# Layer 0 in one plan over both batches, and the keys and values of layers 1 to 3 computed beside the routing

## What was changed

- Layer 0 is unrolled. Its plan spans four rounds for each stream, and rounds 2 and 3 are batch 1; semaphores count one pass with twice the steps. Both `prep` calls stand ahead of the plan, so vo0 exists twice.
- The keys and values of layers 1 to 3 are computed right behind the matmuls that rank the tokens, ahead of the first expert pass. They use PSUM banks that the ranks leave alone (1, 3 to 7).
- VectorE writes k_all and v_bd ahead of expert pass 0, and quantises the layer 2 weights and builds k_bd between pass 0 and pass 1. k_bd and v_bd move behind the expert weights in SBUF.

The diff, cut to its core (the rest renumbers semaphore counts in the same way):

```diff
-PLAN = {STEPS1: plan(STEPS1, ROUNDS)}
+PLAN = {STEPS1: plan(STEPS1, B * ROUNDS)}
 ...
+        vo0.append(keep("vo0_1", [P, NCH, D]))
 ...
         w_in0 = [keep(f"w_in0{s}", [P, 2, KC, F0]) for s in range(STREAMS)]
         w_out0 = [keep(f"w_out0{s}", [P, FC0, D]) for s in range(STREAMS)]
+        k_bd = keep("k_bd", [P, B, len(LAYERS), KC, 2 * J])
+        v_bd = keep("v_bd", [P, B, NCH, len(LAYERS), SLOTS * VW])
 ...
+        def v_psum(b, k):
+            cols = len(LAYERS) * SLOTS * ATT
+            if k == NCH - 1:
+                return kv_bank(5 + b)[:, KC * B * J:KC * B * J + cols]
+            return kv_bank((1, 3, 4)[k // 3])[:, k % 3 * cols:(k % 3 + 1) * cols]
 ...
                 dve.wait_ge(kq_sb, 11)
+                if b:
+                    dve.wait_ge(prep_ps.sem, prep_ps.at(0, 0, 3 * b))
 ...
-            with dve.Fori(0, B) as b:
-                link.enter(b, DVE_LINKS1)
+            for b in range(B):
                 prep(b)
-                for f, s, r in order(STEPS1, dict(engine=DV, stats1=ln1a, apply1=ln1b, half0=soft0, half1=soft1, norm=normalise,
-                                                  out1=res1, stats2=ln2a, apply2=ln2b, gate_up=gate_up, out2=res2)):
 ...
-                for s in range(STREAMS):
-                    dve.wait_ge(streams[s].xn_stored, 16 * (b * ROUNDS + ROUNDS))
 ...
+            for s in range(STREAMS):
+                dve.wait_ge(streams[s].xn_stored, 16 * B * ROUNDS)
 ...
-            expert_pass(0, True)
-            with dve.Fori(1, PASSES[1]) as i:
-                expert_pass(i, False)
 ...
             last.then_inc(kv_sb, 1)
+            for b in range(B):
+                dve.wait_ge(kv_ps, 2 + b)
+                for n in range(4):
+                    ks = range(3 * n, min(3 * n + 3, NCH))
+                    m = len(ks) * len(LAYERS)
+                    src = v_psum(b, ks[0])
+                    if n < 3:
+                        src = kv_bank((1, 3, 4)[n])[:, 0:m * SLOTS * ATT]
+                    last = nc.vector.tensor_tensor(
+                        v_bd[:, b, ks[0]:ks[-1] + 1].rearrange("p k l (s d) -> p (k l) s d", d=VW)[:, :, :, 0:ATT],
+                        src.rearrange("p (m s d) -> p m s d", s=SLOTS, d=ATT),
+                        rep(slot_mask[:, ks[0]:ks[-1] + 1].rearrange("p k l s -> p (k l) s"), ATT), ALU.mult)
+                last.then_inc(kv_sb, 1)
+            expert_pass(0, True)
 ...
             last.then_inc(kv_sb, 1)
 ...
-            for b in range(B):
-                dve.wait_ge(kv_ps, 2 + b)
-                for n in range(4):
-                    ks = range(3 * n, min(3 * n + 3, NCH))
-                    m = len(ks) * len(LAYERS)
-                    last = nc.vector.tensor_tensor(
-                        v_bd[:, b, ks[0]:ks[-1] + 1].rearrange("p k l (s d) -> p (k l) s d", d=VW)[:, :, :, 0:ATT],
-                        kv_bank(4 * (1 - b) + n)[:, 0:m * SLOTS * ATT].rearrange("p (m s d) -> p m s d", s=SLOTS, d=ATT),
-                        rep(slot_mask[:, ks[0]:ks[-1] + 1].rearrange("p k l s -> p (k l) s"), ATT), ALU.mult)
-                last.then_inc(kv_sb, 1)
 ...
-            dve.wait_ge(gathered, 16 * NT)
-            for tl in range(NT):
-                last = nc.vector.tensor_tensor(x_all[:, tl, :], rows0[tl], x_all[:, tl, :], ALU.add)
-            link(last)
 ...
             last.then_inc(k_built, 1)
+            with dve.Fori(1, PASSES[1]) as i:
+                expert_pass(i, False)
+            dve.wait_ge(gathered, 16 * NT)
+            for tl in range(NT):
+                last = nc.vector.tensor_tensor(x_all[:, tl, :], rows0[tl], x_all[:, tl, :], ALU.add)
+            link(last)
 ...
-            with pe.Fori(0, B) as b:
+            for b in range(B):
                 prep(b)
 ...
+            b = 0
 ...
             ranks(E0, 1)
+            def values_of(b, ks):
+                for k in ks:
+                    at, cols = FIRST[k] * ATT, SLOTS * ATT
+                    for kc in range(KC):
+                        last = mm(v_psum(b, k), ctx_rep[:, kc, b, k * P % J:k * P % J + P], wv2[:, kc, :, at:at + cols],
+                                  start=kc == 0, stop=kc == KC - 1)
+                return last
+            pe.wait_ge(loaded["p2"], 16 * P2_LOADS)
+            pe.wait_ge(rep_ready, 1)
+            for s in range(STREAMS):
+                pe.wait_ge(streams[s].x_new.sem, streams[s].x_new.at(1, 0, 0))
+            for l in LAYERS:
+                for c in range(KC):
+                    for kc in range(KC):
+                        mm(kv_bank(4 + l)[:, c * B * J:(c + 1) * B * J], w2["wk", l][:, kc, c * P:c * P + P],
+                           ctx_all[:, kc].rearrange("p b j -> p (b j)"), start=kc == 0, stop=kc == KC - 1)
+            values_of(0, range(NCH - 1, NCH))
+            values_of(1, range(NCH - 1, NCH)).then_inc(kv_ps, 1)
+            values_of(0, range(NCH - 1)).then_inc(kv_ps, 1)
+            pe.wait_ge(kv_sb, 2)
+            values_of(1, range(NCH - 1)).then_inc(kv_ps, 1)
+            pe.wait_ge(kv_sb, 3)
             pe.wait_ge(routed, 1)
 ...
-            pe.wait_ge(loaded["p2"], 16 * P2_LOADS)
-            pe.wait_ge(rep_ready, 1)
+            pe.wait_ge(kv_sb, 4)
             for s in range(STREAMS):
                 pe.wait_ge(streams[s].x_new.sem, streams[s].x_new.at(2, 0, 0))
 ...
-            for l in LAYERS:
 ...
-            last.then_inc(kv_ps, 1)
-            for b in range(B):
 ...
-                last.then_inc(kv_ps, 1)
-            pe.wait_ge(kv_sb, 3)
             qps = ps[2][:, 0, 0:D].bitcast(BF16).rearrange("p (c n) -> p c n", c=KC)
```

More of the change, by code:

```diff
@@ L84, in plan @@
             for step in steps:
-                if step in ("rel", "band") and (s or r):
+                if step in ("rel", "band") and (s or r % ROUNDS):
                     continue
@@ L105, in plan @@
     return found
-POOL_LINKS1 = 16
-DVE_LINKS1 = 78
 ATT = 16
@@ L362, in build @@
         vT0 = keep("vT0", [P, C0 * 3 * P + 104])
-        vo0 = keep("vo0", [P, NCH, D])
+        vo0 = [keep("vo0_0", [P, NCH, D])]
         diag_f = keep("diag_f", [P, P])
@@ L407, in build @@
         diag = keep("diag", [P, KC, P])
-        x_q = [keep(f"x_q{s}", [P, D], BF16) for s in range(FLOW2)]
-        x_qT = [keep(f"x_qT{s}", [P, D], BF16) for s in range(FLOW2)]
         mask_in = keep("mask_in", [P, NT * J // 4], I32)
@@ L413, in build @@
         moe_start = offset[0]
-        k_bd = keep("k_bd", [P, B, len(LAYERS), KC, 2 * J])
-        v_bd = keep("v_bd", [P, B, NCH, len(LAYERS), SLOTS * VW])
+        x_qT = [keep(f"x_qT{s}", [P, D], BF16) for s in range(FLOW2)]
         for s in range(STREAMS, FLOW2):
@@ L429, in build @@
             scale.append(keep(f"scale{s}", [P, 2]))
+        x_q = [keep(f"x_q{s}", [P, D], BF16) for s in range(FLOW2)]
         assert offset[0] <= phase_start + 4 * (KC * B * (REPS + len(LAYERS)) * J + len(LAYERS) * 2 * KC * D)
@@ L483, in __init__ @@
                 of = list(LANE2.values()).count(s)
-                self.aggr, self.rstd = count("aggr", 4, 0, 6 * of, 0), count("rstd", 4, 0, 2 * of, 0)
-                self.xn, self.xn_stored = count("xn", 4, 0, 6 * of, 0), sem(f"xn_stored{s}")
-                self.xnT_ps, self.xnT = count("xnT_ps", 4, 1, 0, 1), count("xnT", 4, 1, 0, 1)
+                self.aggr, self.rstd = count("aggr", 8, 0, 6 * of, 0), count("rstd", 8, 0, 2 * of, 0)
+                self.xn, self.xn_stored = count("xn", 8, 0, 6 * of, 0), sem(f"xn_stored{s}")
+                self.xnT_ps, self.xnT = count("xnT_ps", 8, 1, 0, 1), count("xnT", 8, 1, 0, 1)
                 if first:
[L489 to L498, removed]
+                    self.q_ps, self.q = count("q_ps", 12, 0, 0, 0), count("q", 12, 0, 0, 0)
+                self.s_ps = count("s_ps", 16, 0, 0, 0)
+                self.p_sub, self.p_exp = count("p_sub", 16, 0, 0, 0), count("p_exp", 8, 0, 3 * of, 0)
+                self.pT_ps, self.pT = count("pT_ps", 12, 0, 0, 0), count("pT", 12, 0, 0, 0)
+                self.o = count("o", 4, 0, 0, 0)
+                self.f_ps, self.f, self.fm = count("f_ps", 4, 1, 0, 2), count("f", 4, 1, 0, 2), count("fm", 4, 1, of, 2)
+                self.y_ps, self.x_new = count("y_ps", 8, 1, 0, 1), count("x_new", 8, 1, 0, 1, start=1)
                 self.in_loaded, self.out_loaded, self.rows_loaded, self.y_out = (
@@ L631, in _ @@
             sp.dma_start(wq0[:], t["Wq0"].rearrange("(c p) n -> p c n", p=P)).then_inc(loaded["rel"], 16)
-            sp.dma_start(vo0[LAST_CH:LAST_CH + 1, NCH - 1, :], t["bo0"]).then_inc(loaded["rest"], 16)
+            sp.dma_start(vo0[0][LAST_CH:LAST_CH + 1, NCH - 1, :], t["bo0"]).then_inc(loaded["rest"], 16)
             sp.wait_ge(kq_ps, 2)
@@ L641, in _ @@
                 sp.dma_start(dst[:], t[src]).then_inc(loaded["shape"], 16)
+            sp.wait_ge(kq_ps, 10)
+            sp.dma_start(vo0[1][LAST_CH:LAST_CH + 1, NCH - 1, :], t["bo0"]).then_inc(loaded["rest"], 16)
             sp.wait_ge(consts, CONSTS)
@@ L646, in _ @@
```

(115 more changed lines are left out.)

23 lines of the change are left out of this document (11 added, 12 removed).

## The computation

```python
def _L0_xattn_ref(x, context, Wq, Wk, Wv, ..., Wo, bo, rel_k, rel_v, alpha, beta):
    q = _heads(x @ Wq)
    k, v = _heads(ctx_t @ Wk), _heads(ctx_t @ Wv)
    sim = jnp.einsum('bihd,bjhd->bhij', q, k) * SCALE
    dist = jnp.clip(jnp.arange(TEXT)[None, :] - jnp.arange(nq)[:, None], -MAXREL, MAXREL) + MAXREL
    sim = sim + jnp.einsum('bihd,ijd->bhij', q, rel_k[dist]) * SCALE
    attn = jax.nn.softmax(sim, axis=-1)
    out = jnp.einsum('bhij,bjhd->bihd', attn, v) + jnp.einsum('bhij,ijd->bihd', attn, rel_v[dist])
    ...
    return out.reshape(b, nq, INNER) @ Wo + bo

def _L0_ffn_ref(...):            # 32 experts, one for each token, and a shared FFN
    shared_out = _swiglu(x, shared_gate_w, shared_up_w, shared_down_w)
    logits = x @ gate_w
    topk_ids = jnp.argmax(logits, axis=-1)
    xs = x * jax.nn.sigmoid(jnp.max(logits, axis=-1))[:, None]
    ...                          # sort by expert, grouped SwiGLU, back in order
    return (shared_out + routed_out).reshape(b, s, h)

# layer l = 1, 2, 3: x = x + xattn_l(layernorm(x), ctx, ctx); x = x + ffn_l(layernorm(x))
# xattn_l has keys ctx @ Wk_l and values ctx @ Wv_l, which don't depend on x
```

## Where the time went without the edit

| what | before |
|---|---|
| median of 3 runs | 1723.74 us (1718.49 to 1730.4) |
| the profiled execution's own time | 1728.34 us |
| its span | 1726.7 us |
| PE busy | 1510.1 us (87%) |
| DVE busy | 713.0 us (41%) |
| ACT busy | 546.5 us (32%) |
| POOL busy | 629.4 us (36%) |
| mean granted TensorE clock | 0.926 |

### Profiler output for the unedited kernel

The page is one execution under the profiler, slowest core; times in us unless marked ns, Lnnn a source line. Parts: engine busy times, 40 slices in busy tenths (PEclk is TensorE's granted clock), DMA queues, the critical chain, the costliest instruction groups (busy, mean ns, idle before and its releaser), DMA issues.

```text
span 1726.7 us, 29452 instructions
## 1 busy us (share of the span) xinstructions
PE 1510.1 (87%) x11160; PEld 1370.5 (79%) x11160; DVE 713.0 (41%) x1436; ACT 546.5 (32%) x997; POOL 629.4 (36%) x999
## 2 busy tenths in 40 slices
PE   6789877993699999959999999989199999999994
PEld 6578855882699999848888888878199999999993
DVE  2458327555122212355777676677511111111113
ACT  3222122120222222126665755524022222222220
POOL 2010100113544444363556455344234444444440
PEclk9789978996799999969999999979599999999997
DMA  9210011005877765200000000000302402042004
GB/s 330 99 49 1 14 54 39 10 13 179 313 260 257 257 199 183 76 18 1 1 10 7 5 4 5 1 1 22 155 19 97 165 24 96 21 165 95 21 15 152
DMA packets 84691, 148.35 MB, mean 86 GB/s; under 512 B 32251, under 2 KB 67520, under 8 KB 77571
## 3 DMA queue, kind: packets, MB, share of 16 engines
q0 software_dynamic: 32256, 98.11, 16.6%
q1 hardware_dynamic: 52354, 49.15, 8.7%
HBM read 237.19 MB, written 32.15 MB: 156 GB/s over the span
## 4 chain that ended last, share of the span: by engine, by line
PE 74%; DVE 11%; DMA 5%; issue 4%; POOL 3%; ACT 2%; DVEq 0%; SPq 0%; POOLq 0%; ACTq 0%
PE banks L2057 17%; PE banks L1770 13%; PE banks L2066 8%; PE banks L1778 6%; PE banks L1937 6%; PE banks L1761 3%; PE banks L1923 3%; PE banks L1897 2%; PE banks L1955 2%; PE banks L1910 2%; PE banks L1986 2%; DVE mx L1205 1%; PE banks L1879 1%; POOL xn L848 1%; PE banks L1975 1%
## 5 line engine op out<-in xcount | busy, mean ns | idle before, releaser
L2057 PE MATMUL banks<-x_inT,w_in 128*128 128x128 f32 x2560 | 293.0, 277 | 0.8 <-DMA w_in<-w_in,load_now 0.7
L2057 PEld LDWEIGHTS banks<-x_inT,w_in 128*128 128x128 f32 x2560 | 289.7, 193 | 2.1 <-DMA w_in<-w_in,load_now 0.9
L1770 PE MATMUL banks<-xnT,w_in 128*128 128x128 f32 x1536 | 175.7, 277 | 0.0
L1770 PEld LDWEIGHTS banks<-xnT,w_in 128*128 128x128 f32 x1536 | 174.0, 193 | 0.4
L1582 DVE TENSOR_TENSOR hid<-banks,act 128x512 f32<-128x512 f32 x80 | 55.4, 692 | 282.7 <-ACT act L1137 282.7
L2066 PE MATMUL banks<-w_out,hid 128*128 128x256 f32 x640 | 141.4, 379 | 0.0
L910 ACT ACTIVATE xnT<-banks 128x256 f32<-128x256 f32 x208 | 74.3, 385 | 197.1 <-PE banks L1661 128.3
L910 ACT ACTIVATE probsT<-banks 128x512 f32<-128x512 f32 (+4 forms) x210 | 99.4, 502 | 106.7 <-PE banks L1725 52.1
L2066 PEld LDWEIGHTS banks<-w_out,hid 128*128 128x128 f32 x640 | 120.1, 190 | 15.5
L848 POOL TENSOR_SCALAR xn<-x_all,mean_var,rstd 128x256 f32<-128x256 f32 x96 | 127.9, 1332 | 10.1
L764 POOL TENSOR_SCALAR rstd<-mean_var 128x1 f32<-128x1 f32 x32 | 7.0, 220 | 315.5 <-DVE mean_var L1170 315.4
(11 more groups left out here) (265 smaller groups left out, 2593.2 us busy)
## 6 DMA issues: line engine op xcount, KB each, us to landing
sorted_dram<-zeros SPq DMA_DIRECT2D x6, 1024.0 KB, 10.2
xn<-sorted_dram SPq DMA_DIRECT2D x48, 128.0 KB, 4.6
y_dram<-qT SPq DMA_DIRECT2D x48, 128.0 KB, 3.0
xn_dram<-xn POOLq DMA_DIRECT2D x32, 128.0 KB, 2.0
rows<-y_dram SPq DMA_DIRECT2D x8, 512.0 KB, 7.3
rel_dram<-rel_q SPq DMA_DIRECT2D x2, 1632.0 KB, 6.2
band_dram<-rel_q SPq DMA_DIRECT2D x2, 1264.0 KB, 4.4
x_all<-x SPq DMA_DIRECT2D x2, 1024.0 KB, 9.6
```

The lines of the kernel that those rows point to most:

```text
L1770: last = mm(ps[s][:, a, f * P:f * P + P], w[:, kc, f * P:f * P + P], xnT[s][:, kc, :], start=kc == 0, stop=kc == KC - 1)
L2057: last = mm(ps[2 * s + 1 - n][:, a, f * BLK:(f + 1) * BLK], w_in3[s][:, a, kc, at:at + P], x_inT[s][:, kc, :], start=kc == 0, stop=kc == K ...
```

## Measured

Change in run time: -0.8%.

The changed kernel takes 1712.76 us (median of 5 runs, 1711.7 to 1717.56) against 1724.47 us before (median of 5, 1718.49 to 1734.65). The ratio is 0.992, with a 95% interval of 0.9891 to 0.9949: 11.7 us faster.

A forecast was written before the change was run, and what follows sets the result against it. TensorE bounds layer 0 once its streams run, but not around the batch boundary. Gains of 9 + 9.5 + 2.5 + 2.4, about 23 us off 1723.7 us, give 1701 us, range 1685 to 1717 us.

The forecast's parts named there:

- The batch boundary: Layer 0, before batch 1's first transpose: one plan closes the gap, batch 1's values move to the start; about 9 us back.
- the 19 us gap: The 19 us before batch 1's first transpose, holding 11.3 us of TensorE work at 0.73, mostly making vo0 behind VectorE copies.
- The stretch behind the relative scores: 44 us after batch 1's relative scores, about 19 us of full-clock capacity lost behind two DRAM trips; 9 to 10 us back.
- The full clock in the relative scores: Relative scores at the batch boundary in layer 0: running them at full clock gives 2 to 3 us.
- Keys and values: 13.3 us of matmuls moved ahead of the experts, ending about when sorted rows land; experts start warm: zero, plus or minus 4 us.
- k_bd: Its building, 2.4 us, leaves the chain before layer 1.
- the four gains that the prediction named: Batch boundary 9 us, stretch after the relative scores 9.5, full clock in the relative scores 2.5, building of k_bd 2.4.
- The way to slower: VectorE and TensorE stand still for whole trips, keys and values delay the first expert pass 15 us: about 1742 us.

## Review

### Why the prediction was right in its direction and half its size

**The main cause.** The kernel became faster because layer 0 no longer drains between its batches. With the plan over both batches alone the kernel took 1712.12 us, as with the whole change (1712.76 us), against about 1725 us before; with the keys and values moved alone it took 1725.88 us, which is no change (ratio 0.9998, 0.9982 to 1.0013). By the trace the stretch from the first transposes of batch 0 to the relative scores of batch 1 went from 188.2 to 171.8 us, and layer 0 ended 13.9 us earlier. The predicted range, 1685 to 1717 us, holds the measured 1712.8 us; of the predicted gain of 23 us, 11.7 us came. It is half because the preparation of batch 1 cost 11.3 us at the start, the hole behind batch 1's relative scores stayed for the most part, and 7.5 us went again in layers 1 to 3, where the clock was half for 62.0 us instead of 40.8 us.

**The batch boundary, forecast 9 us: right in kind, about 5 us.** The prediction set the 19 us gap against a preparation that costs "most of 10 us" at the start. The gap did close, for 16.4 us. The preparation cost 11.3 us, since at the start nothing runs beside it: 3.3 us of VectorE copies ahead of it, then 34 matmuls. Without this preparation the kernel was 9.1 us faster than the changed one, and its first transposes came at 43.55 us and not at 54.23 us. The net is 5.1 us. That stretch, 188.2 us before and 171.8 us after, took 169 to 173 us in four more kernels with the merged plan (the plan alone, the second preparation left out, the trips known to the scheduler, the trips left out), so the gain of some 16 us does not hang on one trace.

**The stretch behind the relative scores, forecast 9 to 10 us: the step that was mis-sized, 6.6 us, and its reason was only a small part.** The prediction said that the trips through DRAM stop the engines, because the plan doesn't know of them. Leaving out the relative terms of batch 1 made the kernel 26.7 us faster (one run). Leaving out only their transfers made it 6.6 us faster; in its trace VectorE's wait of 6.2 us for the trip of the scores is gone, and the band's trip was worth under 1 us. The rest is the arithmetic and its order. TensorE is held for 14 us, while ScalarE copies between the query projection and four small groups of matmuls, and in these 14 us VectorE waits for 13.0 us, as the waits of VectorE between 222 and 280 us in the kernel after show (us in total, times, longest):

```profile
DVE mx L1224 <- ACT probs L982: 13.0, 1, 13.0
DVE probs L1208 <- DMA rel_s<-rel_dram: 6.2, 1, 6.2
```

The prediction named the second line and not the first, which is twice as long. The plan puts an exponential of stream 1 behind ScalarE's copies, so a stream that had nothing to do with the relative terms waited for them, and VectorE with it. Putting the trips into the plan took the second wait away, left the first (12.8 us), and won nothing (1712.76 us): it filled the middle of the layer, and left stream 0, which carries all relative terms, to finish alone at the end with TensorE busy for 16.6 of its last 25 us. No run took the first wait away, so what it costs is not shown: how the 20 us that are left divide between held TensorE, the delayed exponential and 6 us of VectorE for the band was not measured.

**The full clock in the relative scores, forecast 2 to 3 us: 1.2 us.** Their 14.9 us became 13.7 us. They began at the full clock, but it fell to half at 235.1 us, within the third of the four small groups, after 5 us in which TensorE, waiting for ScalarE between the groups, was busy for 2.3 us. In the kernel without the trips the same matmuls kept the full clock to their end; there the last group took 0.97 us and not 1.74 us, and the whole 12.6 us.

**Keys and values, forecast zero, plus or minus 4 us: right.** Their matmuls ended at 427.9 us and VectorE's copies of them held the experts' first two transposes until 430.1 us; the next waited 0.7 us for the sorted rows. In three more kernels with both parts (the second preparation left out, the trips in the plan, the trips left out) all eight followed VectorE's copies with no wait for the rows, so nothing is left to spare in this place. The experts' first matmuls came 47.1 us behind the start of the routing, against 48.0 us. The first group of 128 then took 14.5 instead of 15.9 us, since TensorE came to it at the full clock.

**k_bd, forecast 2.4 us: right in the trace, unseen in the times.** The way from the last expert rows to layer 1 became 4.7 us shorter: 2.4 us for k_bd, and 2.2 us because the store of the last rows took 1.71 instead of 3.94 us. The 3.94 us belong to the profiled execution of the kernel before: in the traces of the plan alone, the keys and values alone, and the kernels without the second preparation and without the trips it took 1.70 or 1.71 us.

**What the sum left out.** Layer 1 began 20.9 us earlier. That is near the forecast of 23 us, in part by luck: the four gains that the prediction named measured 15.3 us, and the rest lies in stretches that it put at nothing, 2.2 us of it in that one slow store. Then 7.5 us went again in the same instructions of layers 1 to 3. The term that the sum lacks is the clock there. These are the times from the first normalised tile of layer 1 to the last of layer 3, and how much of each the granted clock was half, by one profile of each kernel:

| kernel | layers 1 to 3, us | at half clock, us |
|---|---|---|
| before | 460.7 | 40.8 |
| the plan alone | 459.6 | 39.8 |
| the keys and values alone | 459.4 | 39.6 |
| both parts: the kernel after | 468.2 | 62.0 |
| after, second preparation left out | 465.4 | 52.4 |
| after, relative terms of batch 1 left out | 465.4 | 52.4 |
| after, trips in the plan | 468.4 | 62.2 |
| after, transfers of the relative terms left out | 468.3 | 62.1 |

The time follows the half-clock time in all eight. Against before, the kernel after has 21.2 us more of it, which by an estimate (half of that, if TensorE never waited) is worth up to 10.6 us; 7.5 us were measured. In the kernel after the clock was half from 706.2 to 743.7 us, 13.9 us of it in layer 1, where before it was half from 733.2 to 757.1 and from 763.9 to 767.3 us, 9.9 us in layer 1; that difference cost nearly nothing, as the 25th normalisation of a tile came 112.6 us behind the first, against 113.0 us. About 3 us were lost near 135 to 165 us into the layers, where the clock was half for 10.2 us instead of 3.4 us, and about 4 us in the last 40 us. The windows of the last 38 us, before and then after, show those (length, busy us of PE, weight loads, DVE, ACT and POOL, granted clock, DMA share and GB/s):

```profile
1173.29:1211.29 38.00, 32.63 (x267) 28.85 (x266) 24.71 (x46) 16.20 (x32) 18.38 (x29) 0.91 0.07 25
```

```profile
1159.96:1197.96 38.00, 34.49 (x241) 30.06 (x240) 21.83 (x40) 13.30 (x26) 14.94 (x21) 0.77 0.06 21
```

TensorE is busy for longer, at a lower clock, and gets less done. Half clock came at 1160.1 us for 6.8 us and at 1184.0 us for 3.4 us, at places where the kernel before kept the full clock. Why it falls there in all five kernels with both parts and in none of the three others stays open: whether it is the two parts together, or the moment at which layer 1 begins, was not isolated.

**The way to slower, 1742 us.** The prediction named two costs for it, engines that stand still for the whole of the trips and 15 us for the experts. It doesn't say how they add up to 18 us over before, and the kernel before already had the trips, so their waits are no new cost. Neither came in that size: VectorE waited 6.2 us for the scores, and the experts began 0.9 us sooner behind the routing than before.

### What to carry to other kernels

Before a loop is merged over its iterations, ask of each step at the boundary where it goes: a preparation that moves to the front stands there with nothing beside it, and is paid in full. Read a fill phase by the list of waits, and look for the one engine (here ScalarE, between small matmuls) behind which the streams that have no part in it are queued; the visible DMA wait may be the smaller one, and taking it away may win nothing. If one stream carries extra work, a better order in the middle can come back as a tail of that stream alone, so compare the end of the plan as well as the hole that was filled. And when a change shifts the rest of the kernel in time, compare the half-clock time of the stretches whose instructions are the same: here it ate 7.5 of 20.9 us.

### What the runs showed of the hardware

The same 34 fp32 matmuls of the preparation, at the same place, took 7.59 us in one kernel, 9.28 us in three and 10.31 us in one. In the first the clock was full throughout; in the three it was half for 3.4 us of them, and in the last for 5.5 us (from 44.8 to 51.6 us, the matmuls beginning at 46.1 us). The added time is about half of the half-clock time. The Trainium skill, TensorE: Matmul & The Clock Gate, Part 1: The HAM clock gate, says that the monitor behind the clock runs free of the kernel's start, so that the point of change moves from run to run. These traces, one run each of five kernels whose work is the same up to there, agree in that the point moved. In a kernel with many short idle phases the sum of it may be some us: of 28 runs of the kernel before taken beside the experiments, the fastest, 1716.82 us, had a mean granted clock of 0.933, and the four above 1730 us had 0.925 or 0.926.

The trip of the relative scores through DRAM took 9.9 us, of which VectorE waited for 6.2 us, since only one other step stood in its order ahead of the one that needs the data. The Trainium skill, DMA: Bandwidth & Descriptors, Rules for kernel authors, advises to issue a transfer early, to compute, and to wait for it late. With other streams' steps put in front of that one, the wait was gone, as that advice has it, but the kernel took 1712.76 us with and without: the time was lost again at the end of the layer.
